# Routing the last sequence in one piece from uncentred rows, and carrying expert weights with the gathered rows

**Trace summary.** The page is one execution under the profiler, slowest core; times in us unless marked ns, Lnnn a source line. Parts: engine busy times, 40 slices in busy tenths (PEclk is TensorE's granted clock), DMA queues, the critical chain, the costliest instruction groups (busy, mean ns, idle before and its releaser), DMA issues.

```text
span 736.8 us, 10028 instructions
## 1 busy us (share of the span) xinstructions
PE 694.8 (94%) x2867; PEld 447.6 (61%) x2868; DVE 585.6 (79%) x1427; ACT 237.8 (32%) x480; POOL 246.1 (33%) x395
## 2 busy tenths in 40 slices
PE   5978979999999989999988999999999999999996
PEld 4445665568556756775884666666665555656564
DVE  3899989977868584477786888888888888888883
ACT  1576747586376345223102111111111111111110
POOL 2133442524322342320003233333333343434323
PEclk8999979999999999999999999999999999999999
DMA  9133000200040045023106883111133352525112
GB/s 318 58 112 116 0 1 1 115 0 1 31 143 1 1 148 209 1 85 123 58 0 202 298 283 73 28 29 28 28 93 114 78 138 59 148 48 174 29 16 28
DMA packets 37271, 63.00 MB, mean 86 GB/s; under 512 B 3376, under 2 KB 26992, under 8 KB 37232
## 3 DMA queue, kind: packets, MB, share of 16 engines
q1 hardware_dynamic: 29744, 52.54, 20.6%
q0 software_dynamic: 7488, 9.97, 8.1%
HBM read 52.73 MB, written 9.76 MB: 85 GB/s over the span
## 4 chain that ended last, share of the span: by engine, by line
PE 74%; DVE 15%; issue 3%; POOL 3%; ACT 3%; DMA 2%; DVEq 0%; POOLq 0%; ACTq 0%
PE ps L1077 25%; PE ps L1098 12%; PE ps L745 4%; PE ps L757 4%; PE ps L771 4%; PE ps L439 3%; PE ps L1086 3%; PE ps L494 3%; PE ps L561 3%; DVE big L1642 2%; PE ps L711 2%; DVE big L1662 2%; PE ps L618 2%; PE ps L508 2%; DVE big L2238 2%
## 5 line engine op out<-in xcount | busy, mean ns | idle before, releaser
L2238 DVE STREAM_TRANSPOSE big<-big 32x224 f32<-32x224 f32 x560 | 225.4, 403 | 8.4
L1077 PE MATMUL ps<-big 128*128 x512 | 198.3, 540 | 1.3 <-ACT big L1543 0.7
L1077 PEld LDWEIGHTS ps<-big 128*128 128x128 f32 x512 | 96.8, 190 | 87.9 <-issue 86.6
L1098 PE MATMUL ps<-big 128*128 x448 | 102.2, 380 | 1.0 <-DVE big L2238 0.6
L1549 ACT ACTIVATE big<-ps 128x896 f32<-128x896 f32 x36 | 33.0, 917 | 200.7 <-PE ps L1077 177.5
L2286 POOL TENSOR_TENSOR big<-big 128x1 f32<-128x1 f32 x110 | 38.4, 349 | 163.4 <-DVE big L2247 143.1
L1098 PEld LDWEIGHTS ps<-big 128*128 128x128 f32 x448 | 82.7, 190 | 11.7 <-issue 1.8
L2254 DVE TENSOR_TENSOR big<-big,ps 128x896 f32<-128x896 f32 x36 | 39.1, 1088 | 41.0 <-PE ps L1077 36.4
L439 PEld LDWEIGHTS ps<-big 128*128 128x128 f32 x319 | 39.5, 144 | 37.5 <-issue 26.3
L439 PE MATMUL ps<-big 128*128 128x128 f32 x319 | 51.8, 277 | 7.9 <-ACT big L1180 2.3
L1642 DVE SCALAR_TENSOR_TENSOR big<-ps,big 128x511 f32<-128x511 f32 (+2 forms) x72 | 52.9, 746 | 6.2 <-ACT big L1199 4.4
(11 more groups left out here) (224 smaller groups left out, 1037.9 us busy)
## 6 DMA issues: line engine op xcount, KB each, us to landing
big<-in_w SPq DMA_DIRECT2D x36, 896.0 KB, 7.4
big<-cum_rows SPq DMA_DIRECT2D x16, 512.0 KB, 5.4
out_rows<-big SPq DMA_DIRECT2D x4, 512.0 KB, 2.9
xn_rows<-big SPq DMA_DIRECT2D x4, 512.0 KB, 3.2
big<-in_hidden SPq DMA_DIRECT2D x1, 1536.0 KB, 12.6
big<-in_in_proj SPq DMA_DIRECT2D x1, 1288.0 KB, 7.5
big<-in_gate SPq DMA_DIRECT2D x1, 640.0 KB, 13.1
big<-in_up SPq DMA_DIRECT2D x1, 640.0 KB, 8.2
```

What stands on the lines that cost most here:

```text
L1077: last = mm(bank(bk + n)[:, 0:HALF], xT[:, k, :], expert_cols(e, off + k * M + n * HALF, HALF), start=(k == 0), stop=(k == KD - 1))
L1098: last = mm(bank(7)[:, 0:D], hTs[:, half, j * P:(j + 1) * P], expert_cols(e, 2 * KD * M + j * D, D), start=(j == 0), stop=(j == MB - 1))
L2238: last = V.transpose(hTs[c * SQ:(c + 1) * SQ, half, :].rearrange("p (j t) -> p j t", j=MB)[:, :, q * SQ:(q + 1) * SQ], ha[q * SQ:(q + 1) * ...
```

**Old kernel.**

| | before |
|---|---|
| median of 3 runs | 739.1 us (735.88 to 762.37) |
| profiled execution | 738.58 us, span 736.8 us |
| TensorE busy | 694.8 us (94%) |
| VectorE busy | 585.6 us (79%) |
| GpSimd busy | 246.1 us (33%) |
| ScalarE busy | 237.8 us (32%) |
| mean granted TensorE clock | 0.982 |

**Task.**

```python
x = x + _L0_attn_ref(_layernorm(x), ...)          # mixer, then gated MLP (inter 704)
x = x + _L0_ffn_ref(_layernorm(x), gate_w, w1, w2, w3)

def _L0_ffn_ref(x, gate_w, w1, w2, w3):           # E = 8, TOP_K = 2, M = 896
    router_probs = softmax(x @ gate_w)
    topk_w, topk_idx = top_k(router_probs, 2)
    topk_w = topk_w / sum(topk_w)
    # rows sorted by expert, each through its expert, weighted and summed
    h = silu(ragged_dot(x_sorted, w1)) * ragged_dot(x_sorted, w3)
    out = ragged_dot(h, w2)
    return sum over k of topk_w[k] * out[k]
```

**Patch.** Two things are changed together.

First, the last sequence is no longer routed in halves. Its logits are made from the rows x as they leave the MLP, ahead of the layer norm, with router weights from which the mean over the rows of the matrix has been subtracted (`wrc`). A positive factor per token (`rs2`) is all that then lacks, so the picks need no norm; the factor multiplies the difference of the two best logits ahead of the exponential. The rows are turned in three parts (two tiles, one, one), the first ahead of the last down product, and all four tiles are then picked, placed and listed together. The logits are read from PSUM.

Second, the expert weights leave the lists. For each token a row of 8 weights (`wide`, zero but for its two experts) is stored beside xn in `xn_rows`, whose rows grow from 256 to 264 floats, and comes with the gathered row; VectorE picks the weight of the tile's expert with a one-hot row, `own_weight`, in two steps per tile. The lists, the one-hot products on TensorE, the list copies and the table lookups halve.

```diff
-    xn_rows = nc.dram_tensor("xn_rows", [TOKENS + P, D], F32).ap()
+    xn_rows = nc.dram_tensor("xn_rows", [TOKENS + P, DW], F32).ap()   # DW = D + E
 ...
@@ sync
             load_next(EARLY)
             store_x1(3)
+            before = slice(0, (SEQS - 1) * CH)
+            sp.wait_ge(wide_ready, SEQS - 1)
+            sp.dma_start(wide_tiles[:, before, :], wide[:, before, :]).then_inc(wide_out, 16)
             store_xn(3)
+            last = slice((SEQS - 1) * CH, SEQS * CH)
+            sp.wait_ge(wide_ready, SEQS)
+            sp.dma_start(wide_tiles[:, last, :], wide[:, last, :]).then_inc(wide_out, 16)
...
@@ tensor
+            def raw_turn(part):
+                ts = RAW[part]
+                pe.wait_ge(down_taken, nth(SEQS - 1, CH, ts.stop - 1))
+                pe.wait_ge(xnT_taken, (SEQS - 1) * (CH // 2) + part)
                 for k in range(KD):
                     for t in range(ts.start, ts.stop):
-                        last = transposed(bank(TURN0 + k)[:, t * P:(t + 1) * P], xn[:, t, k * P:(k + 1) * P])
+                        last = transposed(bank(TURN0 + k)[:, t * P:(t + 1) * P], x[:, (SEQS - 1) * CH + t, k * P:(k + 1) * P])
                 last.then_inc(xnT_ps, 1)
...
                 for k in range(TOP):
-                    for i, hot in enumerate((hot_token, hot_weight)):
-                        last = mm(bank(STATES)[:, i * P:(i + 1) * P], hot[n][:, t * TOP + k, :], hot_slot[n][:, t * TOP + k, :],
+                    last = mm(bank(STATES)[:, 0:P], hot_token[n][:, t * TOP + k, :], hot_slot[n][:, t * TOP + k, :],
...
             mlp_down(3, 2)
+            raw_turn(0)
             mlp_down(3, 3)
-            turn_half(0)
-            half_logits(0)
+            raw_turn(1)
+            raw_logits(0)
+            raw_turn(2)
+            raw_logits(1)
+            raw_logits(2)
             place_(0, 0)
...
             place_(0, 3)
-            turn_half(1)
-            half_logits(1)
             place_(1, 0)
             place_(1, 1)
+            positions(3)
             place_(1, 2)
             place_(1, 3)
-            positions(3, HALVES[0][1])
             place_(2, 0)
...
-            positions(4, HALVES[1][1])
             place_(3, 0)
...
@@ vector
             route_place(2)
             route_block(2)
+            route_rec(2)
+            slots(2)
+            route_list(2)
             add_mlp(3, 0)
             add_mlp(3, 1)
-            ln2_stats(3, HALVES[0][1], 2)
             add_mlp(3, 2)
-            xn_(3, HALVES[0][1], 3)
+            ln2_stats(3, HALVES[0], 3)
             add_mlp(3, 3)
-            slots(2)
-            ln2_stats(3, HALVES[1][1], 4, 1)
-            xn_(4, HALVES[1][1], 3)
-            route_list(2, 0, ALL, None)
-            route_list(2, 1, ALL, None)
-            route_pick(3, HALVES[0][1], 3)
-            route_next(3, HALVES[0][1], 3)
-            route_weigh(3, HALVES[0][1])
-            route_pick(4, HALVES[1][1], 3)
-            route_next(4, HALVES[1][1], 3)
-            route_weigh(4, HALVES[1][1])
-            route_rec(3, HALVES[0][1], 3)
-            route_rec(4, HALVES[1][1], 3)
-            route_slots(3, HALVES[0][1], 3, half_rt)
-            route_place(3, HALVES[0][1], 3)
-            route_block(3, HALVES[0][1], 3)
-            route_list(3, 0, HALVES[0][1], 3)
-            slots(3, HALVES[0][1], 3)
-            route_slots(4, HALVES[1][1], 3, half_rt)
-            route_list(3, 1, HALVES[0][1], 3)
-            route_place(4, HALVES[1][1], 3)
-            slots(4, HALVES[1][1], 3)
-            route_block(4, HALVES[1][1], 3)
-            route_list(4, 0, HALVES[1][1], 3)
-            route_list(4, 1, HALVES[1][1], 3)
+            ln2_stats(3, HALVES[1], 4, 1)
+            xn_(3, HALVES[0], 3)
+            route_pick(3)
+            route_next(3)
+            route_weigh(3)
+            xn_(4, HALVES[1], 3)
+            route_slots(3)
+            route_rec(3)
+            route_place(3)
+            route_block(3)
+            route_list(3)
+            slots(3, HALVES[0])
+            slots(3, HALVES[1])
             table()
 
             v.wait_ge(recT_ps, 1)
-            V.tensor_scalar(ids, bank(MISC)[:, 0:TILES], cst[:, C_ROW:C_ROW + 1], float(TOKENS), ALU.add, ALU.add)
-            V.tensor_copy(wts, bank(MISC)[:, TILES:2 * TILES]).then_inc(ids_ready, 1)
+            V.tensor_scalar(ids, bank(MISC)[:, 0:TILES], cst[:, C_ROW:C_ROW + 1], float(TOKENS), ALU.add, ALU.add).then_inc(ids_ready, 1)
+            V.tensor_tensor(one_of, erowf.unsqueeze(2).to_broadcast([P, TILES, E]),
+                            cst[:, C_SINGLE:C_SINGLE + E].unsqueeze(1).to_broadcast([P, TILES, E]), ALU.is_equal)
             v.wait_ge(ids_ready, 1)
             table_mixed()
 
+            def own_weight(i, pair, half):
+                v.wait_ge(xg_in[half], 16 * (pair + 1))
+                V.tensor_tensor(own_w, xg[:, half, D:DW], one_of[:, bass.ds(i, 1), :].rearrange("p a b -> p (a b)"), ALU.mult).then_inc(own_picked, 1)
+                v.wait_ge(own_picked, i + 1)
+                V.tensor_reduce(wts[:, bass.ds(i, 1)], own_w, AX, ALU.add).then_inc(own_ready, 1)
...
             def tile(i, half, prev, ...):
...
                 turned(i, half)
+                own_weight(i + 1, (i + 1) // 2 if pair is None else pair + half, 1 - half)
                 if prev:
                     weigh(i - 1, 1 - half, not second)
...
@@ gpsimd
             g.wait_ge(pads_out, 32)
+            g.wait_ge(wide_out, 32)
...
                     g.wait_ge(xT_ps, i + 3)
+                    g.wait_ge(own_picked, i + 3)
                     pass_wait(7)
                     gather(i + 4, 1 - odd)
                     add_rows(i, 1 - odd)
```

More of the change, by code:

```diff
@@ L202, in build @@
         hot_token = tuple(cols(CH * TOP, E * LIST) for _ in range(SEQS))
-        hot_weight = tuple(cols(CH * TOP, E * LIST) for _ in range(SEQS))
         hot_slot = tuple(cols(CH * TOP, P) for _ in range(SEQS))
-        lists = cols(2 * P)
+        lists = cols(P)
         upto_q = cols(CH * TOP, LIST + 1)
@@ L229, in build @@
         vec = cols(N_VEC)
-        wr = cols(KD, E)
+        wr, wrc = cols(KD, E), cols(KD, E)
+        wsum = cols(E)
+        wide = cols(SEQS * CH, E)
+        own_w = cols(E)
+        both = cols(CH, E)
         aneg = cols(HEADS)
@@ L237, in build @@
         token = cols(CH, TOP)
-        weight = tuple(cols(CH, TOP) for _ in range(SEQS))
+        weight = cols(CH)
         place = tuple(cols(CH, TOP) for _ in range(SEQS))
@@ L654, in logits @@
                     pe.wait_ge(o_taken, nth(n + 2, CH, part))
+                if n == 0 and part == 0:
+                    pe.wait_ge(dec_taken, SEQS)
+                    for k in range(KD):
+                        mm(bank(MISC)[:, M_DT:M_DT + E], ones, wr[:, k, :], start=(k == 0), stop=(k == KD - 1))
                 for t in range(2):
@@ L719, in choose @@
                 pe.wait_ge(chosen_ready, 1)
[L720 to L723, removed]
+                pe.wait_ge(pos_taken, SEQS)
+                mm(bank(MISC)[:, 0:TILES], lists, chosen, start=True, stop=True).then_inc(recT_ps, 1)
             def mlp_gate(n, j):
@@ L1054, in choose_mixed @@
                 pe.wait_ge(chosen_m_ready, 1)
[L1055 to L1059, removed]
+                mm(bank(TURN1)[:, 0:MIXED], lists, chosen_m[:, 0, :], start=True, stop=True)
+                last = mm(bank(TURN1)[HR:P, MIXED:2 * MIXED], lists[:, 0:HR], chosen_m[:, 1, :], start=True, stop=True)
                 last.then_inc(recM_ps, 1)
@@ L1280, in half_copy @@
                 A(h2T[:, :, q], bank(TURN0, 2).rearrange("p (k n) -> p k n", k=KD)[:, :, q], ACT.Copy).then_inc(xnT_taken, 1)
[L1282 to L1291, removed]
             def lists_copy():
                 act.wait_ge(lists_ps, 1)
-                A(lists, bank(STATES)[:, 0:2 * P], ACT.Copy).then_inc(lists_taken, 1)
+                A(lists, bank(STATES)[:, 0:P], ACT.Copy).then_inc(lists_taken, 1)
             def route_exp(n):
@@ L1532, in _ @@
             route_exp(2)
[L1533 to L1538, removed]
+            raw_copy(0)
+            raw_copy(1)
+            raw_copy(2)
+            route_exp(3)
             lists_copy()
@@ L1769, in route_next @@
[L1769 to L1774, removed]
+                if n < SEQS - 1:
+                    v.wait_ge(lg_taken, n + 1)
+                else:
+                    v.wait_ge(lg_ps, n + len(RAW))
@@ L1775, in route_next @@
+                top_.then(V.tensor_reduce(rmx, l, AX, ALU.max))
+                pick(l, rmx, picked[n][:, :, 0, :], rm1, ALL)
+            def route_next(n):
+                l = lg if n < SEQS - 1 else raw_lg()
+                o1, o2 = (picked[n][:, :, k, :] for k in range(TOP))
+                top_.then(V.scalar_tensor_tensor(rq, o1, LEAST, l, ALU.mult, ALU.add))
+                top_.then(V.tensor_reduce(rmx2, rq, AX, ALU.max))
+                pick(rq, rmx2, o2, rm2, ALL)
                 top_.end()
```

(45 more changed lines are left out.)

162 lines of the change are left out of this document (77 added, 85 removed).

**Estimate beforehand.** VectorE was taken to bound the changed stage and TensorE the expert tiles. 8.2 us off up to the first expert product, with one more one-hot of 0.46 us, gave 7.7 us net: 738.6 to 731 us, range 726.5 to 738.

**After the run.** New time over old: 0.9957, so close to no change.

The changed kernel takes 734.8 us (median of 18 runs, 732.65 to 738.0) against 738.7 us (18 runs) before: ratio 0.9957, 95% interval 0.9941 to 0.9974. That is 3.2 us faster by the ratio and 3.9 us by the medians. It lies in the forecast range (726.5 to 738), but it is half or less of the 7.7 us that were forecast (731). The profiled execution took 736.37 us, with a span of 734.6 us and a mean granted clock of 0.977 (before: 736.8 us and 0.982). It is 1.6 us slower than the median of its 18 runs, while the profiled execution before stands at its median; so the difference of the two profiles (2.2 us) is smaller than that of the kernels.

The account below looks back on a forecast made before the run.

Parts of the forecast that it names:

- VectorE bounds the stage, and small steps cost nearly the same for two tiles as for four: From the MLP's last addition to the token ids, VectorE bounds; a small step takes 0.19 us for four tiles, hardly less for two.
- the sum of steps: VectorE work said to leave the stretch: second picks, lists and slot matrix of sequence 2, weight list, second slot steps; 8.8 us.
- The delay of the last down product is a cost of 1 us: In the last MLP, turning the rows one addition earlier was said to delay the last down product by some 1 us.
- On TensorE the list products follow VectorE: Ahead of the token ids, the list products (32 pieces in 5.47 us) were said to halve and so follow VectorE.
- The clock at the start of the experts: A TensorE idle for longer ahead of the experts may start them at the lower clock, for 2 or 3 us.
- The tiles pay nothing for own_weight: In each expert tile, two more VectorE steps, an estimated 0.45 us, were said to fit into 0.97 us idle, costing nothing.
- The strongest way to a slower kernel: In the expert stage, the two steps take 1.4 us; each of some 34 tiles loses 0.45 us, 15 us in all, 746 us.
- Gathers have a tile to spare: In the expert stage, gathers were said to wait one transpose block longer and have a tile to spare.
- One more one-hot, 0.46 us: Between the token ids and the first expert product, one added one-hot was said to cost 0.46 us.

**Why the prediction was wrong by half.**

The forecast was 731 us, 7.7 us less than the profiled 738.6: the token ids 8.2 us earlier, less 0.46 us for one more one-hot, and no cost in the expert stage. The changed kernel took 734.8 us, ratio 0.9957 (0.9941 to 0.9974) to the kernel before. Two steps failed: that TensorE's list products follow VectorE once they are halved, and that a later gather costs nothing because gathers have a tile to spare.

**Main cause.** The kernel is faster because the token ids of the expert stage are ready 6.1 us sooner, counted from the start of the last MLP's down products (29.87 against 35.98 us). By one profiled execution each, both parts of the change bring half: with only the routing in one piece the ids came 3.3 us sooner, with only the weights moved into the gathered rows 3.2 us. In whole time neither part alone was clear of no change (738.3 us, ratio 0.9955 to 1.0019, and 737.2 us, 0.9952 to 1.0016, 10 runs each). The change isn't faster by more because TensorE's clock and the chain of adds at the end took back part of it: besides what the ids lost to the clock, 1.7 us in the first expert products and 1.2 us in the tail of the profiled execution. What stands from the first down product to the end is 3.2 us (383.93 against 387.11).

**VectorE bounds the stage, and small steps cost nearly the same for two tiles as for four.** Right in the main. From the last addition to the ids 25.3 us became 17.9, so 7.4 us left, of the 8.8 us that the sum of steps gave. But 8.8 less the 1 us of the delayed down product is 7.8, not the 8.2 that went into the forecast; nothing accounts for the 0.4. And TensorE was nearly as full as VectorE: in the kernel before VectorE stood idle for only 1.8 us from the last addition to the ids, but the chain of waits ran through TensorE and its copies from 360.3 to 377.1 us.

**The delay of the last down product is a cost of 1 us.** The delay came (the last addition 1.3 us later, with TensorE waiting 0.68 us for an addition and turning rows for the next 0.66), but taking it away won nothing. With the first turn put behind the down product the last addition was 1.2 us earlier and the logits were not (14.5 against 14.3 us after the first down product), since TensorE then waited 0.78 us for ScalarE's copy of the turned rows.

**On TensorE the list products follow VectorE.** These are the products that build the token lists out of one-hot matrices. This step failed, and it is the larger part of the ids' miss of 2.1 us. The clock fell to 0.50 (1.2 GHz) while 24 pieces of list products stood in TensorE's queue ahead of the positions, the short products with the places of the tokens that VectorE needs next. They took 4.57 us, and the positions began 2.06 us after VectorE had made their input. In an execution in which the clock held there, the same 24 pieces took 2.94 us and the positions came 1.64 us sooner; that kernel differs only in the expert stage (own_weight ahead of the transposes), so the difference is one of executions. At the end of the lists 16 pieces at the low clock took 3.62 us, where half of the 5.47 us that 32 had taken before is 2.7; with idle products in the gap ahead of them they took 2.05, and the ids came 0.6 us sooner. The forecast looked at the number of pieces and not at the clock they would run at.

**The clock at the start of the experts.** It was named as a risk of 2 or 3 us and left out of the sum. In the profiled execution it came, with 1.69 us: 16 products in 7.97 us instead of 6.28. With idle products in the gaps they took 6.28 us. But so they did in two other executions of the same routing without them, although the clock had been low shortly before. So this loss belongs to an execution, not to the kernel, and that the idle products cure it isn't shown. The changed stage loses somewhere in nearly every execution: three slow stretches after, one before, in the profiles.

What TensorE did ahead of the first fall: it turned rows, waited 0.68 us for VectorE, and formed logits of 8 columns each, busy 4.87 of the 5 us before. Ahead of the second it had been idle for 3.07 us. The Trainium skill, page "TensorE: Matmul & The Clock Gate", section "What's actually happening", says that the clock is gated between 1.2 and 2.4 GHz by how busy the engine has lately been, and that the phase of this differs from run to run. The traces agree on the two levels (0.50 and 1.00), and on the phase: with the same products ahead, the first fall came at 366 us in one execution and at 372 in another. The second fall, behind 3.07 us of idleness, fits too. The first came behind a stretch that the profile shows as 97% busy; as far as that share tells how busy the engine was, the trace doesn't bear the rule out there.

**The tiles pay nothing for own_weight.** Right for the tiles: 9.26 us each, and 325.4 us from the first to the last product against 325.3. The two steps took 0.63 us with their waits where 0.45 had been estimated, of 0.97 us idle. The strongest way to a slower kernel (1.4 us a tile) was far off.

**Gathers have a tile to spare.** The gathers had, but what stands behind them on GpSimd had not. This step failed for 1.2 us. The gather now waits for `own_weight`, which comes right before the scaling, so it is issued ahead of the add that used to be issued at once. In the tiles that is hidden. In the tail the first add of tile 31 starts a chain to the end (two adds, a drain, four adds that each wait for the one before, 4.6 to 4.8 us apart), and it started 1.8 us later in relation to its tile. From the last scaling to the end it took 7.63 us instead of 6.44; with `own_weight` ahead of the transposes 6.72, and with the weights left in the lists 6.56. The Trainium skill, page "DMA: Bandwidth & Descriptors", section "Rules for kernel authors", asks to wait for an accumulating DMA before the next one on the same bytes. The kernel does so (GpSimd waits 2.08 to 2.28 us for the add before, in the tail), which is why an add that starts late can't be caught up; no run here leaves the wait out.

**One more one-hot, 0.46 us.** It was paid and given back: two products of mixed rows fewer (0.60 us instead of 0.94). From ids to the first expert product 5.58 us passed, against 5.66.

**Ahead of the stage** the change costs a little that the forecast left out: four pieces for the column sums of the router weights on TensorE (the stretch with them took 1.26 us instead of 0.81) and a longer preparation of weights on VectorE (two steps more, 0.36 us for the first sequence). Executions differ there by up to 5 us for reasons outside the change, so the whole of it isn't read from two traces.

The ledger of the profiled executions, from the first down product: 7.7 us forecast, less 2.1 in the ids, less 1.7 in the first expert products, less 1.2 in the tail, less 0.1 in the tiles, plus 0.5 of the one-hot that cost nothing, is 3.1; measured 3.2. It is the ledger of one execution, 1.6 us above the median of its kernel, so it holds more loss than the typical run; the 1.7 us above all needn't be in it. With three edits at once (idle products in TensorE's gaps, own_weight ahead of the transposes, the first turn behind the last down product) the kernel took 731.6 us in 4 runs, ratio 0.9895 (0.9845 to 0.9945), which is what had been forecast for the change alone. Own_weight ahead of the transposes alone took 731.4 us in its one run, in an execution whose clock fell late, so the share of each edit isn't shown.

What stays open: why the clock fell at 364 to 366 us in four of the kernels that route in one piece with short lists, at 372 in another, and not at all in the one execution with the long lists. Idle products ahead of that place were not tried.

**What to carry to other kernels.**

When a stage is shortened on one engine, look at what TensorE does in it afterwards. In seven of the eight traces here the clock stood at half somewhere in the stage, and where a short product that others wait for stands behind them in the queue, the loss lands on the path. With idle products in the known gaps the last 16 pieces of the lists took 2.05 us instead of 3.62, and the first expert product on VectorE came 2.3 us sooner in the one execution that was profiled with them alone.

When an in-order engine gets a new wait, check every instruction behind that wait, not only the one that waits. A gather with a tile to spare pushed back an add that had none.

Compare two traces by sections from a common event. The stage of the change began up to 5 us apart in executions of nearly equal kernels, more than the whole effect. And take a profile for one execution: the routing in one piece alone was as short in its trace as the whole change, and 3.5 us slower in the medians.

**What the hardware showed that was not expected.**

- The granted clock fell to 0.50 at 366 us although TensorE was busy for 4.87 of the 5 us before it, with turns and products of 8 columns, and in two other executions it held behind the same products; a busy share near one on the page is no sign that the clock will hold.
- One dependent pair of 8-column steps on VectorE with waits on registers, inside a loop, took 0.63 us to the next step (0.17 and 0.16 busy). For the last tile, outside the loop and with waits on constants, the same pair took 0.32 us (718.09 to 718.41).
- Adds of 128 rows with an indirect DMA that wait for each other follow every 4.6 to 4.8 us in the kernel after, of which 1.57 us are the issue on GpSimd.
